# Graph attention with a 4096x4096 adjacency: scores formed from the loaded rows in place, and upper blocks multiplied one at a time

### Which function is being tuned?

```python
# x: 4096x128, adj: 4096x4096 (mostly zero, the rest positive), W: 128x128, a: 256x1
h = maximum(layernorm(x), 0)
hw = h @ W
pos = (adj > 0); neg = (adj < 0)
h_plus, h_minus = pos @ hw, neg @ hw
a1, a2 = a[:128], a[128:]
e_plus  = leaky_relu(h_plus @ a1 + h_minus @ a2, 0.2)      # one number for each row
e_minus = leaky_relu(h_minus @ a1 + h_plus @ a2, 0.2)
scores = where(adj > 0, e_plus[None, :], NEG_INF)
scores = where(adj < 0, e_minus[None, :], scores)
attn = softmax(scores, axis=1)
out = x + (attn * adj) @ hw
```

### What does the change do?

The first pass no longer goes through TensorE. In the preamble u is spread over all 128 partitions (u_wide, 128x4096, by a matmul with a widened W*a1). VectorE then scores upper blocks where they lie in the load buffers: one pass computes (adj > 0) * u_wide and its sum over the row, for 1024 elements of each partition at a time (72 pieces). The load buffers become 8 slots of 1 MB. There are four kinds of load: "k" (block is scored, kept in its slot and multiplied; 15 of them, all diagonal blocks among these), "b" (a block that is only scored; 5), "s" (whole row tiles of 2048 columns, or two tiles of 1024, only scored; 16) and "l" (block that is only multiplied; 49). The order of the 85 loads, their slots, the order of the 64 block products (in 33 groups, each with its own accumulation and post) and the order of VectorE's instructions are written out in tables. In VECTOR_ORDER, S is a scoring piece, L the subtract of a chunk or O an output, P the post of a group, E the scores of a row group and G the low part of G. Transposes run 2 chunks ahead (3 before) in two fixed pairs of PSUM banks. x is no longer kept: its buffer is in the last two slots and its rows are loaded again for the outputs. In the preamble, the layer norm goes in two halves, hw's copies move from VectorE to ScalarE, and the function tables of ScalarE are loaded early. The fallback path for other inputs, which is not executed with these, loads x itself.

```diff
+SLOTS, EVACUATED, AHEAD = 8, 4, 2
+
+PRODUCT_BANKS, SUMS_BANKS = (5, 6), (4, 7)
...
+LOADS = """
+k00:0 b02:1 k01:2 b03:3 s041:4 l10:5 s043:6 s042:7 s040:1 s143:3 k12:4 k23:6 k11:5 b13:7 s140:1
+l21:3 s142:0 s141:2 l20:7 k22:1 s240:0 s243:2 s242:3 k33:0 l30:7 s241:2 l31:5 l32:3 l40:7 s362:5
+k34:2 l41:3 s360:4 l42:1 s460:5 b35:7 l43:1 s462:4 k45:3 l52:7 l53:1 k44:5 l51:6 k56:0 b57:4 l50:7
+l54:1 k55:6 l60:7 l62:5 l63:4 l61:2 l65:1 l64:7 k67:4 l70:5 l71:1 l74:6 l04:3 l72:6 k66:2 l75:7
+l73:6 l17:5 l76:6 k77:1 l13:7 l05:6 l07:0 l35:6 l03:1 l02:4 l14:2 l26:3 l46:4 l06:0 l36:1 l27:2
+l15:0 l16:7 l24:0 l37:5 l47:7 l25:3 l57:2
+"""
+
+
+PRODUCTS = """
+10 00 01 21 20 11 30 31 32 12 22 40 42 41 43 23 33 52 53 51 50 44 34 54 60 63 62 65 55 45 74 61 64
+72 70 73 71 75 76 56 05 77 67 66 04 02 07 03 14 06 13 15 17 16 26 27 24 25 35 36 47 46 57 37
+"""
+
+
+
+VECTOR_ORDER = """
+SSSSSSSS SSSSSSLL SLSESSGS SSLPLSLS SLSSSSSS ESSGSSSS PLLSLSLS LPSLSPLL SELSGLSL LSLPLSSP LLSLPLSS
+LSLSELLS GLSLSPLL SLPSLSPL LSLSELSG LSLLSLSL PLSLPLSL PLLPELGL LSLSLLLL PLLPLLPL LPLSLSLL PELGLLLL
+LLSLSLLL LPELGPLL LPLLPLLO LPLLLOLL LLLLPLLP LLPLLOLL LLLLPLLO LLLLLLPL LOLPLLLL LPLLPOOP O
+"""
+
+
+G_BEFORE_CHUNK = (3, 7, 16, 29, 39, 51, 69, 81)
...
+class Piece:
+
+
+    def __init__(self, load, half):
+        self.load, self.half = load, half
+        if load.kind != "s":
+            self.tiles, self.start, self.width = (2 * half, 2 * half + 1), load.column, 1
+        elif load.column == 6:
+            self.tiles, self.start, self.width = (load.tile + half,), 6, 2
         else:
...
+            self.tiles, self.start, self.width = (load.tile,), load.column + 2 * half, 2
...
+    groups, chunks = [], []
+    for text in PRODUCTS.split():
+        row, column = int(text[0]), int(text[1])
+        if not groups or (groups[-1].row, groups[-1].lower) != (row, column < row):
+            groups.append(Group(len(groups), row, column < row))
+        for half in range(2):
+            stage = Stage(None, CHUNK_STAGE)
+            stage.chunk, stage.group, stage.row, stage.column, stage.half = len(chunks), groups[-1], row, column, half
+            stage.load = block_of[row, column]
+            groups[-1].chunks.append(stage)
+            chunks.append(stage)
...
+    outputs = sorted((last[q].chunks[-1].chunk, q) for q in range(quads))
+    stages, number = [], 0
+    for chunk in chunks + [None]:
+        while number < quads and (chunk is None or chunk.chunk >= outputs[number][0] + 5):
+            stage = Stage(None, OUTPUT_STAGE)
+            stage.number, stage.row, stage.group = number, outputs[number][1], last[outputs[number][1]]
+            stages.append(stage)
+            number += 1
+        if chunk:
+            stages.append(chunk)
...
+                if not before and load.slot >= SLOTS - 2:
+                    for g in range(NG // 2 * (load.slot - SLOTS + 2), NG // 2 * (load.slot - SLOTS + 3)):
+                        sp.wait_ge(xn_ready[g], 1)
+                if before and before.last_stage is not None:
+                    sp.wait_ge(transposed, before.last_stage + 1)
+                if before and before.last_piece is not None:
+                    sp.wait_ge(scored, before.last_piece.rows_done)
+                rows = adj_rows[:, load.row * QT:(load.row + 1) * QT, :]
+                start = load.column * QW
...
-                if it.kind == MASKED:
-                    nc.scalar.activation(mask[:, s, :], ps[:, it.bank, :].bitcast(BF16), ACT.Copy).then_inc(first_read, 1)
...
+            root(0)
+            act.wait_ge(wT_done, 1)
+            nc.scalar.activation(W_T[:, :], ps[:, 6, 0:F], ACT.Copy).then_inc(wT_copied, 1)
+            normalize(0)
+            act.wait_ge(wa_done, 1)
+            nc.scalar.activation(W_aug[:, F:F + 2], ps[:, 7, 0:2], ACT.Copy).then_inc(wa_copied, 1)
+            act.wait_ge(wa_copied, 1)
+            act.wait_ge(const_ready, 2)
+            nc.scalar.activation(wa_wide[:, :], ones[:, :], ACT.Copy, scale=W_aug[:, F:F + 1]).then_inc(wa_widened, 1)
+            copy_hT(0)
             normalize(1)
-            evacuate(items[0])
-            copy_hT(0)
-            normalize(3)
+            root(1)
+            act.wait_ge(std_ready, 2)
+            nc.scalar.activation(warm[:, 1:2], warm[:, 0:1], ACT.Exp)
+            copy_u(0)
             copy_hT(1)
+            copy_hw(0)
...
+            for q in range(QUADS + 1):
+                for stage in chunks[G_BEFORE_CHUNK[q - 1] if q else 0:G_BEFORE_CHUNK[q] if q < QUADS else len(chunks)]:
+
+                    s = stage.chunk % EVACUATED
+                    pair = 2 * (stage.n % 2)
+                    act.wait_ge(transposed, stage.n + 1)
+                    if stage.chunk >= EVACUATED:
+                        act.wait_ge(multiplied, stage.chunk - EVACUATED + 1)
+                    nc.scalar.activation(high[:, s, :], ps[:, pair:pair + 2, :].rearrange("p b n -> p (b n)"),
+                                         ACT.Copy).then_inc(first_read, 1)
+                    act.wait_ge(first_read, stage.chunk + 1)
+                    nc.scalar.activation(mask[:, s, :], high[:, s, :].bitcast(FP32), ACT.Sign).then_inc(act_masked, 1)
...
+            def widen_u(g):
+                pe.wait_ge(hT_copied, g + 1)
+                if g >= 2:
+                    pe.wait_ge(u_wide_copied, g - 1)
+                nc.tensor.matmul(ps[:, 2 + g % 2, :], wa_wide[:, :], hT[:, g % HT, :], start=True, stop=True)\
+                    .then_inc(u_wide_done, 1)
...
-                                tr = nc.tensor.transpose(ps[:, it.bank, :].bitcast(BF16)[:, to:to + P],
-                                                         row_mask[:, it.mask % MASKS, at], ident_bf[:, :])
...
+            def transpose(stage):
+                pair = 2 * (stage.n % 2)
+                if stage.n >= 2:
+
+                    pe.wait_ge(evacuated, stage.n - 1)
...
+                if first and group.n >= 2:
+                    pe.wait_ge(group_posted, group.n - 1)
+                pe.wait_ge(evacuated, stage.n + 1)
+                pe.wait_ge(G_ready, c + 1 + FREE_QUAD)
...
+            ahead = 0
+            for stage in stages:
+                while ahead < len(stages) and ahead <= stage.n + AHEAD and not (
+                        stages[ahead].kind == OUTPUT_STAGE and stages[ahead].group.chunks[-1].n >= stage.n):
+                    transpose(stages[ahead])
+                    ahead += 1
+                if stage.kind == CHUNK_STAGE:
+                    multiply(stage)
...
-            def mask_rows(it):
-
-                v.wait_ge(chunk_loaded[it.chunk % LOADED], 16 * (it.chunk // LOADED + 1))
-                if it.mask >= MASKS:
-
-                    v.wait_ge(transposed, masked[it.mask - MASKS].n + 1)
-                nc.vector.tensor_scalar(row_mask[:, it.mask % MASKS, :], loaded_rows[:, it.chunk % LOADED, :],
-                                        0.0, None, ALU.is_gt).then_inc(row_masked, 1)
...
+            def score(piece):
+
+                load = piece.load
+                v.wait_ge(loaded[load.slot][piece.half], 16 * (load.use + 1))
+                if load.row == 0:
+                    v.wait_ge(u_wide_copied, piece.start + piece.width)
+                width = piece.width * QW
+                for k, tile in enumerate(piece.tiles):
+                    at = piece.half * CHUNK + k * width
+                    number = piece.rows_before + k
+                    if number >= 2:
+                        v.wait_ge(scored, number - 1)
+                    nc.vector.scalar_tensor_tensor(
+                        selected[:, number % 2, 0:width], slots[:, load.slot, at:at + width], 0.0,
+                        u_wide[:, piece.start * QW:piece.start * QW + width], ALU.is_gt, ALU.mult,
+                        accum_out=score_parts[:, load.row, tile, piece.part:piece.part + 1]).then_inc(scored, 1)
+
+            def subtract_high(stage):
+
+                s, pair = stage.chunk % EVACUATED, 2 * (stage.n % 2)
+                v.wait_ge(first_read, stage.chunk + 1)
+                nc.vector.tensor_tensor(low[:, s, :], ps[:, pair:pair + 2, :].rearrange("p b n -> p (b n)"),
+                                        high[:, s, :].bitcast(FP32), ALU.subtract).then_inc(evacuated, 1)
...
+                v.wait_ge(multiplied, group.chunks[-1].chunk + 1)
+                if group.is_first:
+                    nc.vector.tensor_copy(all_T, product)
+                    done = nc.vector.tensor_copy(sums[:, rows, used], mask_sums)
                 else:
...
+                    nc.vector.tensor_tensor(all_T, product, all_T, ALU.add)
+                    done = nc.vector.tensor_tensor(sums[:, rows, used], mask_sums, sums[:, rows, used], ALU.add)
...
+            def score_rows(q):
+
+                rows = slice(q * QT, (q + 1) * QT)
+                parts = len(starts[q])
+                if q:
```

(144 more changed lines are left out.)

481 lines of the change are left out of this document (203 added, 278 removed).

### Where does the old version spend its time?

How to read it: one execution, slowest core, us unless ns; L and a number is a source line. 1 busy time by engine, 2 the same in 40 slices (tenths; PEclk the granted TensorE clock), 3 DMA queues, 4 the chain that set the end, 5 groups by cost and what they waited for, 6 DMA issues and landing times.

```text
span 444.3 us, 10285 instructions
## 1 busy us (share of the span) xinstructions
PE 402.5 (91%) x4099; PEld 337.1 (76%) x4099; DVE 255.2 (57%) x441; ACT 353.0 (79%) x394; POOL 33.7 (8%) x80
## 2 busy tenths in 40 slices
PE   0597749899999999999999999999999999999993
PEld 0497548788878878788888888888788888888882
DVE  4867625757565655564555654565555655565653
ACT  1576976999998899998989898886788679867970
POOL 0460020202020020200100020000000000000000
PEclk9998967999999999999999999999999999999998
DMA  8999999999999999888778777776687677762001
GB/s 233 349 348 346 349 348 311 341 348 348 347 348 348 349 322 294 260 250 263 234 219 235 200 219 203 212 213 188 202 248 216 184 232 231 208 196 91 1 1 47
DMA packets 114461, 109.78 MB, mean 247 GB/s; under 512 B 3696, under 2 KB 114416, under 8 KB 114416
## 3 DMA queue, kind: packets, MB, share of 16 engines
q1 hardware_dynamic: 113984, 109.07, 80.1%
q10 hardware_dynamic: 432, 0.07, 0.1%
HBM read 107.02 MB, written 2.10 MB: 246 GB/s over the span
## 4 chain that ended last, share of the span: by engine, by line
issue 46%; PE 37%; ACT 9%; DVE 5%; DMA 2%; POOL 1%; SPq 1%; POOLq 0%; ACTq 0%; DVEq 0%
PE ps L562 16%; PE ps L513 11%; PE ps L516 4%; ACT mask L407 4%; PE ps L576 3%; ACT high L409 3%; DVE low L737 2%; PE ps L476 2%; DMA x_sb<-in_x 2%; DVE row_mask L620 1%; PE ps L525 1%; ACT G_high L456 1%; SPq L309 1%; DVE mv L608 1%; POOL G_quad L367 0%
## 5 line engine op out<-in xcount | busy, mean ns | idle before, releaser
L737 DVE TENSOR_TENSOR low<-ps,high 128x1024 fp32r<-128x1024 f32 x128 | 156.7, 1224 | 146.6 <-ACT high L409 146.2
L409 ACT ACTIVATE high<-ps 128x1024 fp32r<-128x1024 f32 x128 | 130.8, 1022 | 46.2 <-PE ps L513 45.7
L513 PE MATMUL ps<-ident,loaded_rows 128*128 128x128 f32 x1024 | 137.6, 278 | 8.1 <-ACT mask L407 5.0
L412 ACT ACTIVATE mask<-high 128x1024 int8<-128x1024 f32 x128 | 135.4, 1058 | 4.1
L513 PEld LDWEIGHTS ps<-ident,loaded_rows 128*128 128x128 f32 x1024 | 110.3, 141 | 9.5 <-issue 8.7
L562 PE MATMUL ps<-high,G_high 128*128 128x512 f32 x256 | 112.6, 440 | 3.5 <-DVE low L737 2.4
L562 PE MATMUL ps<-low,G_high 128*128 128x512 f32 x256 | 101.6, 397 | 0.0
L562 PE MATMUL ps<-high,G_low 128*128 128x512 f32 x256 | 101.4, 396 | 0.0
L576 PEld LDWEIGHTS ps<-cols,mask 128*128 128x128 fp8e4 x1600 | 57.2, 97 | 41.3 <-issue 37.9
L407 ACT ACTIVATE mask<-ps 128x1024 int8<-128x1024 bf16 x72 | 69.5, 1035 | 10.4 <-PE ps L516 5.8
L576 PE MATMUL ps<-cols,mask 128*128 128x3 bf16 (+2 forms) x1600 | 70.5, 166 | 3.5 <-issue 2.5
(11 more groups left out here) (78 smaller groups left out, 132.6 us busy)
## 6 DMA issues: line engine op xcount, KB each, us to landing
loaded_rows<-in_adj SPq DMA_DIRECT2D x200, 512.0 KB, 6.5
x_sb<-in_x SPq DMA_DIRECT2D x4, 512.0 KB, 7.1
out<-out_rows_sb SPq DMA_DIRECT2D x8, 256.0 KB, 2.4
W_aug<-in_L_gnn_W ACTq DMA_DIRECT2D x1, 64.0 KB, 2.2
a_sb<-in_L_gnn_a ACTq DMA_DIRECT2D x2, 0.5 KB, 5.2
```

Of the source, the lines that this page charges most:

```text
L409: nc.scalar.activation(high[:, s, :], ps[:, it.bank:it.bank + 2, :].rearrange("p b n -> p (b n)"), ACT.Copy).then_inc(first_read, 1)
L412: nc.scalar.activation(mask[:, s, :], high[:, s, :].bitcast(FP32), ACT.Sign).then_inc(act_masked, 1)
L513: tr = nc.tensor.transpose(ps[:, it.bank + to // 512, to % 512:to % 512 + P], loaded_rows[:, it.chunk % LOADED, at], ident[:, :])
L737: done = nc.vector.tensor_tensor(low[:, s, :], ps[:, it.bank:it.bank + 2, :].rearrange("p b n -> p (b n)"), high[:, s, :].bitcast(FP32), A ...
```

### What were the times without the change?

| What | Value |
|---|---|
| time, median of 3 runs | 448.18 us |
| the profiled execution: its time, its span | 446.1 us, 444.3 us |
| TensorE (PE) busy | 402.5 us (91%), 4099 matmuls |
| ScalarE (ACT) busy | 353.0 us (79%) |
| VectorE (DVE) busy | 255.2 us (57%) |
| mask chunks: copy of the mask by ScalarE (L407) | 72 x 1035 ns |
| mask chunks: mask by VectorE (L620) | 72 x 687 ns |
| product chunks: high and mask by ScalarE (L409, L412) | 128 x (1022 + 1058) ns |
| HBM read, written | 107.02 MB, 2.10 MB |
| granted TensorE clock from 40 to 80 us | 0.81; otherwise 0.96 to 1.00 up to 425 us |

### Faster or slower?

The kernel now needs 2.6% less time.

The changed kernel takes 434.98 us (median of 4 runs, 432.47 to 435.74) against 447.2 us for the kernel before (4 runs, 444.85 to 448.26): a ratio of 0.974, 95% interval 0.970 to 0.978. It is faster by 2.6%, where the prediction had 396 us with 382 to 418. The profiled execution has a span of 430.6 us.

A forecast was written before the change was run, and what follows sets the result against it. TensorE's product chunks set the pace, loads binding only at the start: 67 us before continuous products, 312 us for 124 chunks, 4 us output transposes, 3 us posts and 8.5 us ending gave 395 us; forecast 396 us, 382 to 418.

The forecast's parts named there:

- what the later part costs: From row 1's G to the end: 124 chunks x 2.52 = 312 us, plus 4 us output transposes, 3 us posts, 8.5 us ending.
- what is removed, and the load volume: TensorE loses all 72 mask chunks, some 73 us, but none of 128 product chunks; loads fall from 109 to some 94 MB.
- products begin near 50 us: Row 0's first product on TensorE: 33 us of loads at 348 GB/s, then 16 us from scores to product.
- TensorE is continuous from 67 us: Start of gapless products once row 1 is scored: 18 loads, about 60 us, and some 7 us for G.
- 16 us from row 0's scores to the first product: At the start, the step from row 0's scores to its first product, taken from the kernel before (50.61 to 66.87).
- The other side: Rival: in VectorE's fixed order each of 72 passes delays its next chunk by 1.15 us or more, 478 us; slower: 0.03.

### Why was the prediction wrong?

**Main cause of the measured outcome.** The change takes some 43 us of busy time off TensorE and gives 29 us of it back as idle time in the start, in which TensorE has nothing to multiply. It waits there for the scaled rows G of row groups 0 and 1. Row 0's hangs on a slow preamble and on GpSimd's steps behind it, row 1's also on VectorE's scoring passes. With the preamble's transposes moved one group ahead, all work kept, the kernel took 418.56 us (ratio 0.939 instead of 0.974); with VectorE's passes cut to 128 elements it took 423.18 us (0.949). With passes cut and the spreading of u left out it took 405.53 us (0.911). In each of them what follows row 1's first product took 325 to 327 us. The last of these is 9.5 us above the forecast of 396 us.

**Right: what the later part costs.** The prediction had 328 us from row 1's G on, at 2.52 us for a chunk. The trace has 326.7 us, with 2.51 us for a chunk and 9.9 us from the last product to the end (8.5 in the sum, 8.3 in the kernel before). The 33 groups with their single blocks cost nothing that can be seen there.

**Right: what is removed, and the load volume.** The prediction foresaw 73 us of mask work removed and none of the product work, and some 94 MB of loads; the page has 93.39 MB read. TensorE's busy time fell by only 43 us, as the spreading came on top (11.7 us, its rows summed), the first products ran at a lower granted clock (0.50, the level of 1.2 GHz, from 60 to 80 us, after TensorE had been mostly idle), and the 73 us were row durations that partly overlap; how much each of these makes was not measured. This didn't matter much, since it was the wait that set the start.

**Wrong, the step that failed: "products begin near 50 us" and "TensorE is continuous from 67 us".** Measured: 75.8 and 103.9 us. These 37 us are the whole miss (431 us of span for 395). The start was computed from the loads alone, 33 us for row 0 and 60 us for 18 loads, at 348 GB/s, with the steps to G added. Row 0's largest score came 30 us later than that; the step from it to the first product gave some 3 us back; and row 1's first product came 28.1 us behind row 0's instead of 17. What was missing:

- The passes need u_wide, and its eighth copy ends at 49.6 us. The preamble's order made each of its 8 groups a round trip, TensorE, ScalarE, TensorE, of 3.3 to 5.4 us; one group ahead, most take 2.19 us, u_wide is complete at 35.9 us, and the first product comes 14.6 us earlier.
- After that VectorE had 7 passes of 1024 elements to do, with three subtracts between, until 62.3 us. Short passes ended this 4.7 us earlier, but the first product stayed where it was: GpSimd's steps behind the preamble take as long. The prediction had sized a pass rightly (1.15 us; they follow one another at 1.15 to 1.2 us) but spread them over the whole run, where they fit between the subtracts, and not over the start, where nothing else hides them.
- Row 1's passes run in VectorE's fixed order behind two waits for GpSimd (3.64 us for the shift, 5.87 us for G), and TensorE then waits 15.0 us. With passes of 128 elements this wait is 7.9 us, and row 1's first product comes 20.0 instead of 28.1 us behind row 0's.

One term was too large: the prediction took 16 us from row 0's scores to the first product, as the kernel before needs between these two instructions (50.61 to 66.87). In the changed kernel it is 9.2 us between the same two (66.56 to 75.78), and 13.0 us from the largest score on, which comes ahead of the reduction. Nor is this a fixed cost behind the scores. With short passes the largest score came 4.7 us earlier and the first product not at all: GpSimd's reduction, 10.2 us after its last operation, began only 2.5 us earlier, and the idle time ahead of its first G grew from 7.3 to 9.8 us.

**The loads were not the limit, but no longer free.** The prediction let them run ahead at the peak rate. In fact a slot is freed only by a pass or by transposes, and the two slots that hold x only by the layer norm. In the first 50 us the queue waited 14.9 us for the layer norm, and from 32 to 37 us nothing was loaded; later it waited for the other two. Its waits from 50 to 104 us in the changed kernel (engine, line <- releaser: us, times, longest):

```profile
SPq L395 <- DVE selected L745: 15.9, 4, 11.5
SPq L404 <- PE ps L644: 15.3, 2, 10.6
SPq L398 <- DVE selected L745: 9.9, 2, 5.9
SPq L404 <- DVE selected L745: 8.4, 3, 5.5
```

The loads followed the late start and did not cause it: ahead of row 1's scores VectorE waited for no load. With short passes it did, for 0.83 us, and with the spreading of u left out and whole passes for 5.75 us, for a block of row 0 in a slot that x still held.

**The other side.** The prediction's rival, that each pass delays the chunk behind it, to 478 us, did not come: from 200 to 240 us TensorE was busy for 40.00 of 40 us, and for 316.0 of the 326.7 us from row 1's first product to the end.

**Open.** How early the loads alone would allow row 1 to be scored was not run: no variant had more than 8 slots. Nor do the runs say what GpSimd does in the 8 to 11 us ahead of its reduction, and in the 7 to 10 us ahead of its first G; no variant took these steps off it, so what the start would be without them was not measured. The variant that moved the transposes ahead changed TensorE's order and ScalarE's together; their shares weren't taken apart.

### What carries over to other kernels?

When work is taken off the bound engine, ask when the first of that engine's work can start, and follow every input of it through each engine, not the loads alone; an average over the run hides passes that all fall due at the start. A step that makes a tile on one engine and has it back from another at once should be one group ahead in both engines' orders: here that alone was worth 15 us. A faster engine brings nothing while another chain to the same result takes as long: VectorE's short passes left row 0's first product where it was. And compare the time from the first steady product to the end over variants: if it stays the same (325 to 327 us here), all that remains to be explained lies ahead of it.

### What did the runs show of the hardware that was not expected?

- GpSimd's partition reduction began 8 to 11 us after the engine's previous ordinary operation in the changed kernel and all six variants (9.5 us and 8.0 to 10.9 us), and again after an earlier reduction had run. In the kernel before, after 20.7 us without work, it began at once (0.1 us after its input), and so did the last reduction of the changed kernel, after 127.9 us without work.
- GpSimd's layer-norm operations on 128x128 took 0.8 us with little beside them and up to 3.0 us beside VectorE's unbroken passes with two inputs in SBUF; eight of them 16.1 instead of 6.5 us. Its small conversions of u took up to 1.20 us for 0.34.
